# A graph network on one core: the order of the dense steps beside the sixth gather pass

**Trace summary.** The page is one execution under the profiler, slowest core; times in us unless marked ns, Lnnn a source line. Parts: engine busy times, 40 slices in busy tenths (PEclk is TensorE's granted clock), DMA queues, the critical chain, the costliest instruction groups (busy, mean ns, idle before and its releaser), DMA issues. The chain is left out here.

```text
span 12651.4 us, 174004 instructions
## 1 busy us (share of the span) xinstructions
PE 7904.1 (62%) x35232; PEld 5851.1 (46%) x35233; DVE 7270.2 (57%) x25906; ACT 2514.1 (20%) x9294; POOL 8217.2 (65%) x8440
## 2 busy tenths in 40 slices
PE   0220029377777777787877686666985555665666
PEld 0100019366666666666766463222763333443443
DVE  9710476277767776776777434776025554554444
ACT  0100002034434433443444222000101110000000
POOL 1777777677767776776777104777027776776777
PEclk9865555577768876877777689999985555555555
DMA  5010233222232232223222101212013333333222
GB/s 185 13 42 0 63 93 95 81 69 76 74 63 76 77 73 66 75 77 66 63 63 62 17 14 34 51 50 47 18 34 98 96 102 85 106 106 85 56 56 52
DMA packets 510120, 841.00 MB, mean 66 GB/s; under 512 B 201701, under 2 KB 336601, under 8 KB 484154
## 3 DMA queue, kind: packets, MB, share of 16 engines
q0 software_dynamic: 264704, 488.83, 17.0%
q1 hardware_dynamic: 237850, 335.57, 8.2%
q10 hardware_dynamic: 7200, 13.11, 0.3%
HBM read 555.82 MB, written 280.97 MB: 66 GB/s over the span
## 5 line engine op out<-in xcount | busy, mean ns | idle before, releaser
L983 POOL DMA_INDIRECT msg<-table,idx_now x6656 | 6558.6, 985 | 3395.6 <-issue 1896.7
L1006 PE MATMUL ps<-oh,msg 128*128 128x128 f32 (+1 forms) x13312 | 4013.3, 424 | 2401.5 <-DMA msg<-table,idx_now 1905.5
L1006 PEld LDWEIGHTS ps<-oh,msg 128*128 128x128 f32 x13312 | 2677.3, 263 | 3939.5 <-DMA msg<-table,idx_now 2788.4
L1038 DVE TENSOR_TENSOR big<-ps,big 128x128 f32 (+1 forms) x6656 | 2123.8, 319 | 2650.0 <-PE ps L1006 1515.4
L1026 DVE TENSOR_SCALAR oh<-iota,node,w 128x128 f32<-128x128 f32 (+1 forms) x3344 | 1055.2, 391 | 33.7 <-issue 20.2
L917 POOL DMA_INDIRECT attr_rows<-big,addr_now x784 | 795.1, 1014 | 294.5 <-issue 234.9
L694 POOL DMA_INDIRECT edge_list<-word_now,addr_now x784 | 808.3, 1031 | 273.9 <-issue 234.7
L996 ACT ACTIVATE idx_now<-idx 128x8 int32 (+1 forms) x840 | 173.5, 207 | 3480.1 <-PE ps L1006 3236.7
L1020 DVE TENSOR_TENSOR oh<-iota,node 128x512 f32<-128x512 f32 x836 | 575.1, 688 | 356.7 <-PE ps L1006 257.5
L379 PE MATMUL ps<-rel_th,rel_oh 128*128 128x19 bf16 x832 | 57.8, 184 | 1054.9 <-DVE rel_th L420 1045.2
L1150 ACT ACTIVATE sorted<-ps 128x259 f32<-128x259 f32 x832 | 321.9, 387 | 1955.7 <-PE ps L1196 1641.8
(11 more groups left out here) (306 smaller groups left out, 14288.1 us busy)
## 6 DMA issues: line engine op xcount, KB each, us to landing
msg<-table,idx_now POOLq DMA_INDIRECT x6656
table<-big SPq DMA_DIRECT2D x100, 1024.0 KB, 4.1
attr_rows<-big SPq DMA_DIRECT2D x52, 1032.0 KB, 26.6
ar<-attr_rows SPq DMA_DIRECT2D x832, 64.5 KB
big<-in_edge_attr SPq DMA_DIRECT2D x48, 1024.0 KB
table<-table_rows SPq DMA_DIRECT2D x150, 256.0 KB
table<-big ACTq DMA_DIRECT2D x50, 256.0 KB, 3.4
edge_list<-word_now,addr_now POOLq DMA_INDIRECT x784, 2.7
```

The costliest lines, as they stand in the source:

```text
L983: g.indirect_dma_start(bufs["msg"][:, s, :], None, table, bass.IndirectOffsetOnAxis(ap=bufs["idx_now"][:, h, s % HALF:s % HALF + 1], axis=0))\
L1006: last = nc.tensor.matmul(sum_of(q, k, width), lhsT=bufs["msg"][:, q * G + k, :], rhs=bufs["oh"][:, (q % 2) * G + k, :], start=True, stop= ...
L1038: v.tensor_tensor(at, sum_of(q, k, width), at, ALU.add).then_inc(g_add.sem, 1)
```

**Starting point.**

| | before |
|---|---|
| median of 3 runs | 12667.9 us |
| the profiled execution's own time | 12653.16 us |
| its span in the trace | 12651.4 us |
| PE busy | 7904.1 us (62%) |
| DVE busy | 7270.2 us (57%) |
| ACT busy | 2514.1 us (20%) |
| POOL busy | 8217.2 us (65%) |
| first gather of the sixth pass issued at | 9373.5 us |

**Task.**

```python
# third layer (three kinds of edges), its second convolution and what follows
h = relu(sums_of_gathered_rows + h @ c2_wroot + c2_b)   # the sums are the sixth pass
x = x + h @ lin_w + lin_b
# fourth layer: normalise, then one table row for each node and each of 16 kinds of edges
h = maximum((x - mean(x)) / sqrt(var(x) + 1e-5), 0.0)
allR = einsum('nbi,rbio->rnbo', h.reshape(n, 4, 32), W1).reshape(16, n, 128)
msg = allR[edge_type, src]                              # gathered in the seventh pass
agg = segment_sum(msg * norm[:, None], dst, num_segments=n)
```

**Modification.** In the sixth pass ACT and DVE do each piece of their dense work one step earlier than before, with the numbers of the steps counted from 0 instead of 1. PE keeps its own steps. So where PE takes an operand from ACT or DVE, the operand is made in the step before; where ACT or DVE takes something from PE, it is made in the same step. The loop behind the last step begins at step 0 accordingly. For the seventh and eighth pass the added step 0 holds no work.

```diff
-            for s in range(1, last + 1 + GATHERED):
+            for s in range(last + 1 + GATHERED):
                 if s <= last:
                     dense(j, s, GROUPS_T)
-                if s > GATHERED:
+                if s >= GATHERED:
                     dense(j + 1, s - GATHERED, GROUPS_T)
...
 # ACT
-                        if s == 1:
+                        if s == 0:
                             act.wait_ge(y_a.sem, y_a.at(j + 1))
...
-                        if s == 3:
+                        if s == 2:
                             act.wait_ge(n_dev.sem, n_dev.at(j + 1))
...
-                        if s == 4:
+                        if s == 3:
                             act.wait_ge(n_var.sem, n_var.at(j + 1))
...
-                        if s in (5, 6):
-                            table16_act(act, j, s - 5)
-                    beside(act, lambda u, s: gather_act(act, u, s), dense, 6)
+                        if s in (4, 5):
+                            table16_act(act, j, s - 4)
+                    beside(act, lambda u, s: gather_act(act, u, s), dense, 5)
 # PE
-                    beside(pe, lambda u, s: gather_pe(pe, u, s % TURN), dense, 6)
+                    beside(pe, lambda u, s: gather_pe(pe, u, s % TURN), dense, 5)
 # DVE
-                        if s == 1:
+                        if s == 0:
                             if not first(j, 1):
                                 v.wait_ge(y_r.sem, y_r.at(j))
...
-                        if s == 2:
+                        if s == 1:
                             v.wait_ge(y_mm.sem, y_mm.at(j + 1))
...
-                        if s == 3:
+                        if s == 2:
                             v.wait_ge(n_mean.sem, n_mean.at(j + 1))
...
-                        if s == 4:
+                        if s == 3:
                             v.wait_ge(n_sd.sem, n_sd.at(j + 1))
...
-                        if s in (5, 6):
-                            table16_dve(v, j, s - 5)
-                    beside(v, lambda u, s: gather_dve(v, u, s, node, w3), dense, 6)
+                        if s in (4, 5):
+                            table16_dve(v, j, s - 4)
+                    beside(v, lambda u, s: gather_dve(v, u, s, node, w3), dense, 5)
```

**Forecast.** The prediction took the sixth pass as bound by POOL, which issues 832 gathers. It summed 28 us less waiting for lists and 9 us less at the end to 37 us, giving 12631 us, range 12612 to 12657.

**After the run.** The edit hardly moved the run time (-0.27%).

The changed kernel took 12634.31 us (median of 9 runs, 12627.67 to 12637.99) against 12667.22 us for the kernel before in 9 runs beside it: 32.9 us less, a ratio of 0.9973 with a 95% interval of 0.9963 to 0.9984.

What follows compares the result with a forecast made beforehand.

Steps and rivals of the forecast that it cites:

- first term: In the sixth pass, POOL's waits for lists of row numbers were to shrink by 28 of 32 us.
- second term: At the sixth pass's end, POOL's 45.56 us idle was to shrink by 9 us, with PE no longer behind.
- the long waits: POOL's 2.00 us wait for a list: 1.7 us of it should go in most of 23 turns.
- the short ones: POOL's second wait, 0.93 us, 30.7 us later behind ACT's square: its 0.6 us may stay in part.
- 32 us as the most that could be won: POOL's 48.0 us over 51 list waits in the sixth pass, less 0.31 us each: some 32 us real waiting.
- a way to a slower kernel: ACT waits for DVE's reciprocal before step 4's list: 63 us added, about 12694 us; slower by over 0.2% given 0.06.
- The single stall: PE stands 4.37 us for DVE's normalised values, after which POOL waits 2.00 us for a list.

Runs made afterwards that it cites:

- front half: The changed kernel with square root, reciprocal, `hs` and table-row copies back at their old steps; add, relu, residual, difference and square stay earlier: 12620.29 us, ratio 0.9970.

**Why the prediction was right, and where it missed.**

The forecast was 12631 us, from two terms: 28 us less waiting of POOL for the lists of row numbers during the sixth pass, and 9 us less idle time behind it. Measured were 12634.31 us, 32.9 us less instead of 37. The mechanism of the first term holds. The second term was wrong: the idle time grew by 1.7 us. A first term that came out 6 us larger made up for about half of that miss, and that the total came so close is luck to this extent.

**The main cause.** PE no longer stands for work that ACT or DVE does in the same step; it sums the gathered groups when they land, ACT copies the lists in time, and POOL issues gathers almost without a break. POOL's real waiting for lists (its waits less 0.31 us each) fell from 32 to 2 us in 1045 us of the pass, and from its first to its last gather the pass became 34.2 us shorter. Moving PE alone a step later gave the whole gain (0.9975 of the kernel before, against 0.9973 for the change), and moving PE along with ACT and DVE, so that it met them in the same step again, gave none (1.0007). So neither the earlier start in the turn nor ACT's new place beside its list copies explains it.

**The first term: the waits during the pass.** The prediction took 28 us for two waits of POOL in each turn, a long one and a short one of which part might stay; from first to last gather the pass became 34.2 us shorter (1086.3 to 1052.1). Added up from the timeline of the kernel before, the long waits, for the list that ACT copies in step 6, hold 27 us beyond the usual 0.31 us, and the short ones, for the list of step 4, hold 8 us more. Both went. The prediction had 32 us as the most that could be won because some of the short waits are put down to issue and not to ACT; it took those gaps to be 0.31 us each, by their mean. One wait stayed: 3.09 us before and 2.79 us after, ahead of the last eight gathers, where rows land slowly.

The prediction also named a way to a slower kernel: ACT copies the list of step 4 behind `hT`, its copy of the normalised values, which waits for DVE's reciprocal, and half of the 5.45 us that ACT stood there could reach POOL in each turn. But ACT's idle time there was 2.89 us after the change in the turn looked at, and POOL waited beyond the usual time for that list only ahead of the last eight gathers. That way did not come about.

**The single stall.** The prediction traced POOL's long wait of 2.00 us to one stall ahead of it, PE's 4.37 us for the normalised values. That takes the last stall of a series for the cause. With the front half of ACT's and DVE's work moved alone the two stalls of PE's table products, 4.4 and 3.1 us, stayed in full, and the gain was whole (0.9970). With PE's two table products moved alone those two shrank from 150 to 18.5 us in all, the stalls for relu, residual and square stayed, and the gain was whole again (0.9977). PE's standing in the dense work over 1000 us of the pass (9400 to 10400 us), added up from its waits, shows the pattern. PE's waits in the gather work for DVE are left out; they don't follow the ratio, with 67.4 us for DVE's sums before and 72.4 us with the front half moved.

| kernel | PE standing, us | PE waiting for rows, us | ratio |
|---|---|---|---|
| before | 333.5 | 39.6 | 1 |
| all three engines a step earlier | 337.1 | 40.8 | 1.0007 |
| table products of PE a step later | 200.2 | 191.5 | 0.9977 |
| front half of ACT and DVE a step earlier | 163.7 | 128.3 | 0.9970 |
| PE alone a step later | 0 | 294.3 | 0.9975 |
| the change | 0 | 294.2 | 0.9973 |

Up to 200 us PE makes up for its standing in the steps without dense work and then waits for rows again. At 333 us it doesn't: its 39.6 us of waits for rows all lie ahead of 9592 us, and from 9600 to 10400 us it does not wait for rows once, against 79.2 us with the front half moved and 137.0 us with the table products moved. So the lag goes from turn to turn, and since ACT lists the row numbers only two and three steps ahead, POOL pays. Where between 200 and 333 us the limit lies was not tried.

**The second term: the drain.** The prediction held that PE's lag put the last chain of dense work 14.5 us behind the last gather, and that 5 or 6 us would be left. It became 16.3 us, and POOL's idle time 47.31 us instead of 45.56. This is the step that failed. PE was indeed behind there in the kernel before, but the rows were hardly sooner: it stood 3.10 us in the dense work after the last gather had been issued, summed six tiles without a wait, and then still waited for the rows of the last two.

```profile
10458.90 0.95 POOL L983 DMA_INDIRECT msg<-table,idx_now  x1 [0.30 <-issue]
...
10464.61 2.09 PE L1895 MATMUL ps<-rel_w,big 32*128 32x512 f32 x8 [3.10 <-DVE big L1909]
...
10470.16 0.53 PE L1006 MATMUL ps<-oh,msg 128*128 128x128 f32 x2 [0.60 <-DMA msg<-table,idx_now]
...
10471.52 0.49 PE L1006 MATMUL ps<-oh,msg 128*128 128x128 f32 x2 [0.82 <-DMA msg<-table,idx_now]
```

So taking PE's lag away could win next to nothing. In the changed kernel PE is no longer behind: it waits for rows, and the product of the gather issued last, at 10439.22 us, runs at 10453.70 us, 14.5 us later, against 12.6 us before. In the middle of a turn a gather issued at 9894.27 us has its product at 9896.76 us, 2.5 us later. The Trainium skill, "DMA: Bandwidth & Descriptors", section "Anatomy of one DMA — SWDGE (gpsimd) path", gives the time of such a transfer as about 2.0 us plus its bytes at 436 GB/s; an estimate from that page for the 64 KB of a gather is 2.15 us, which is near the 2.5 us of the middle of the turn and far from the end of the pass. At the end the tiles are padding, and every padding slot names row 0 of the table. With 128 different rows named instead in the changed kernel, and the same gathers otherwise, POOL's idle time fell to 35.37 us in the one execution timed, and the last chain began 4.3 us after the last gather. So the 5 or 6 us of the prediction are near what is left when rows land in time, and its error was to take PE as the only thing that was late, without asking when the rows landed. Spread padding without the change was not tried.

**What to carry to other kernels.**

Where an engine does side work between pieces of a stream, place the side work one step behind its producers; here it mattered little which engine was moved, as long as the consumer did not meet the producer within the step. Judge stalls by their sum over a period against the time to catch up in it: here stalls that PE made up within the turn cost nothing, and cutting their sum from 333 to 200 us gave all that removing them gave. Before counting on a shorter drain, look at what the last instructions wait for, and at which addresses padded gathers read.

**What the runs showed of the hardware that was not expected.**

Gathers whose 128 indices all name row 0 landed far more slowly than gathers of different rows. Where the pass ends in padding, in the 40 us up to the last gather, the gather queue moved 1.67 MB and took 76.1% of the DMA engines' time; with different rows it moved 2.14 MB and took 20.8%. One execution with the padding's rows spread took 12562.85 us, beside 12618.9 to 12621.09 us for the three variants that had the whole gain and the old padding; the idle time between two passes fell by 9 to 14 us at each of the five places where a pass follows directly on a pass, and only the end of the sixth was looked at closely. Whether another row than row 0 would be as slow, and which part of the path to memory makes it so, was not tried.
